# Constants of a relative attention: fp32 products replaced by three products of rounded and rest parts in 64-row halves, biases moved to the reads of the banks

**Profiler page.** How to read it: one execution, slowest core, us unless ns; L and a number is a source line. 1 busy time by engine, 2 the same in 40 slices (tenths; PEclk the granted TensorE clock), 3 DMA queues, 4 the chain that set the end, 5 groups by cost and what they waited for, 6 DMA issues and landing times. The chain is left out here.

```text
span 2984.0 us, 44686 instructions
## 1 busy us (share of the span) xinstructions
PE 2553.8 (86%) x16776; PEld 1466.0 (49%) x16776; DVE 1854.2 (62%) x3645; ACT 1308.9 (44%) x2520; POOL 448.2 (15%) x1172
## 2 busy tenths in 40 slices
PE   5678898898988578875876999999999999999567
PEld 4345566666665334434444555555555555555343
DVE  3645555555553578865775666666666666666444
ACT  0213444444444146662332555555555555555434
POOL 0233333333333212221000000000000000000000
PEclk9999999999999579996995999999999999999779
DMA  0370331132300232200000000000000000000000
GB/s 30 124 155 6 51 51 24 28 51 51 51 1 1 47 45 33 33 1 26 1 1 9 1 1 1 1 1 1 1 1 1 1 1 1 1 1 1 1 18 13
DMA packets 25405, 64.64 MB, mean 22 GB/s; under 512 B 12905, under 2 KB 13868, under 8 KB 20044
## 3 DMA queue, kind: packets, MB, share of 16 engines
q1 hardware_dynamic: 25196, 61.79, 10.6%
HBM read 30.13 MB, written 9.44 MB: 13 GB/s over the span
## 5 line engine op out<-in xcount | busy, mean ns | idle before, releaser
L1132 DVE TENSOR_REDUCE wide_part<-psum 128x1 f32<-128x512 f32 x1024 | 656.9, 683 | 104.6 <-PE psum L1115 99.0
L432 ACT ACTIVATE wide_probs<-psum 128x512 f32<-128x512 f32 x1024 | 528.6, 604 | 399.1 <-PE psum L1127 373.5
L399 PE MATMUL psum<-wide_probs,X 128*64 128x512 f32 x2048 | 495.7, 605 | 0.0
L959 DVE TENSOR_REDUCE relative_part<-psum 128x1 f32<-128x512 f32 x360 | 233.0, 686 | 119.0 <-PE psum L931 61.0
L1115 PE MATMUL psum<-XH,wide_QH 64*128 64x512 f32 x1024 | 240.8, 463 | 28.8 <-DVE wide_part L1132 28.1
L399 PEld LDWEIGHTS psum<-wide_probs,X 128*64 128x64 f32 x2048 | 124.2, 136 | 230.0 <-issue 148.8
L530 POOL TENSOR_TENSOR H<-H,wide_scaled 128x256 f32<-128x256 f32 x64 | 47.0, 734 | 1181.5 <-DVE wide_scaled L471 1181.5
L1123 PE MATMUL psum<-wide_QH,XH 64*128 64x512 f32 x512 | 201.4, 393 | 0.0
L1122 PE MATMUL psum<-wide_QH,XH 64*128 64x512 f32 x512 | 201.4, 393 | 0.0
L1126 PE MATMUL psum<-wide_QH,XL 64*128 64x512 f32 x512 | 200.7, 392 | 0.0
L1127 PE MATMUL psum<-wide_QH,XL 64*128 64x512 f32 x512 | 200.5, 392 | 0.0
(11 more groups left out here) (308 smaller groups left out, 5157.3 us busy)
## 6 DMA issues: line engine op xcount, KB each, us to landing
rel_L<-turned SPq DMA_DIRECT2D x32, 512.0 KB, 12.1
turned<-rconst_staged SPq DMA_DIRECT2D x32, 256.0 KB, 2.4
rel_Q<-rel_R SPq DMA_DIRECT2D x48, 128.0 KB, 5.5
rel_K<-rel_R SPq DMA_DIRECT2D x48, 128.0 KB, 6.3
causal_Q<-turned SPq DMA_DIRECT2D x42, 128.0 KB, 5.3
causal_K<-turned SPq DMA_DIRECT2D x18, 128.0 KB, 6.3
ids<-tokens_dram SPq DMA_DIRECT2D x1, 2048.0 KB
rconst_turn<-rel_turn_dram SPq DMA_DIRECT2D x1, 2048.0 KB, 10.5
```

Of the source, the lines that this page charges most:

```text
L399: last = nc.tensor.matmul(m.bank(O_BANK)[g * W:(g + 1) * W, seen:], ops.values_of(i.g, i.y * GROUP + r), probs[(i.cycle * GROUP + r) % AHE ...
L432: nc.scalar.activation(probs[n % AHEAD][:, seen:], m.bank(S0 + n % SBANKS)[:, seen:], ACT.Exp).then_inc(exp_done, 1)
L959: return nc.vector.tensor_reduce(out, bank, axis=AX.X, op=ALU.max)
L1132: ops.maximum = lambda i, r, bank, out: nc.vector.tensor_reduce(out, bank, axis=AX.X, op=ALU.max)
```

**Starting point.**

| what | value |
|---|---|
| median of three runs | 2987.33 us |
| the profiled execution, its span | 2985.76 us, 2984.0 us |
| mean granted TensorE clock | 0.946 (1.00 from 60 to 240 us) |
| stage of the change: its first loads issued, first instruction of TensorE, first matmul of the next stage | 88.97, 98.12, 195.44 us |
| landing of the load `rel_masks` that TensorE's first matmul and VectorE's addition to H wait for | 98.09 us |
| VectorE, first combined bank multiplied | 105.64 us |
| one copy of 2048 columns into a table on ScalarE, its rest on VectorE (steps 1 and 4) | 1.89, 2.29 us |
| share of the DMA engines from 125 to 136, 136 to 146, 146 to 156, 156 to 166, 166 to 176, 176 to 186 us | 0.56, 0.29, 0.72, 1.01, 1.00, 0.61 |
| all engines over the span: PE, DVE, ACT, POOL | 86%, 62%, 44%, 15% |

**Task.**

```python
x = (inputs - mu) / jnp.sqrt(var + LN_EPS) * ln_gamma + ln_beta
pe = positional_encoding(S, D)
q = (x @ Wq + bq).reshape(B, S, H, dh)
k = (x @ Wk + bk).reshape(B, S, H, dh)
v = (x @ Wv + bv).reshape(B, S, H, dh)
p = (pe @ Wpos).reshape(S, H, dh)
content_score = jnp.einsum('bshd,bthd->bhst', q + u_bias, k)
pos_score = rel_shift(jnp.einsum('bshd,thd->bhst', q + v_bias, p))
score = (content_score + pos_score) / np.sqrt(D).astype(np.float32)
attn = jax.nn.softmax(score, axis=-1)
ctx = jnp.einsum('bhst,bthd->bshd', attn, v).reshape(B, S, D)
return ctx @ Wout + bout
```

**Change tried.** The products over 66 rows in fp32 become products over 64 rows in fp32r: tokens and weights are each split into a rounded part and a rest, and three products (rounded with rounded, rounded with rest, rest with rounded) are summed in the bank. GpSimd writes each token's 64 channels twice side by side before the transpose, so that the transposed tokens stand on both halves of the 128 rows; one product takes the upper and another the lower half. ScalarE keeps the rounded part of the transposed tokens, VectorE takes the rest from the bank (a new operation in each step). Biases are added by the instructions that read the banks. The zeroing of operands goes from VectorE to GpSimd, ahead of its first addition; two constants that only the next stage reads are loaded last and waited for at the end; `bv` and `bout` get loads and semaphores of their own. The host lays out the weights to suit.

```diff
-    K, PER, NB, PAIRS = D + 2, BANK // P, N // BANK, 2
+    PER, NB, PAIRS = BANK // P, N // BANK, 2
+    TERMS = ((0, 0), (0, 1), (1, 0))
...
-        XT = [m.sbuf(f"{tag}_XT{k}", [K, BANK], F32, c) for k in range(2)]
-        products = [[m.sbuf(f"{tag}_products{p}{k}", [P, 2 * BANK], F32, c) for k in range(2)] for p in range(PAIRS)]
+        twice = m.sbuf(tag + "_twice", [P, BANK], F32, c)
+        XS = [[m.sbuf(f"{tag}_XS{k}{j}", [P, BANK], F32R, c) for k in range(2)] for j in range(2)]
+        summands = [[m.sbuf(f"{tag}_first{p}{k}", [P, BANK], F32, c) for k in range(2)] for p in range(PAIRS)]
+        second = [m.sbuf(f"{tag}_second{p}", [P, BANK], F32, c) for p in range(PAIRS)]
         staged = [[[m.sbuf(f"{tag}_staged{p}{r}{k}", [P, BANK], F32R, c) for k in range(2)] for r in range(2)] for p in range(PAIRS)]
...
+        by_head, places = staged[0][0][1][0:D, 0:PAIRS * P].bitcast(F32), staged[0][1][1][0:D, :].bitcast(F32)
+        by_bias = staged[1][0][1][0:D, 0:PAIRS].bitcast(F32)
...
+        LOADS = ((by_head, "rel_by_head"), (places, "rel_places"), (by_bias, "rel_by_bias"), (wqk[0][:], "rel_qk"),
+                 (wv[0][:], "rel_v"), (scale[:], "rel_scale"), (bias_qk[:], "rel_bias"))
 
         @block.sync
         def _(sp):
-            for tile, name in ((wqk[:], "rel_qk"), (wv[:], "rel_v"), (by_head[:], "rel_by_head"), (places[:], "rel_places"),
-                               (scale[:], "rel_scale"), (bout[:], "rel_bout"), (C[:], "rel_out"), (masks[:], "rel_masks")):
-                source = a[name].partition_broadcast(P) if name == "rel_bout" else a[name]
-                sp.dma_start(tile, source).then_inc(loaded, 16)
+            for tile, name in LOADS:
+                sp.dma_start(tile, a[name]).then_inc(loaded, 16)
             sp.dma_start(turn[:], a["rel_turn"]).then_inc(turn_in, 16)
+            sp.dma_start(bv[:], a["rel_bv"].partition_broadcast(P)).then_inc(bv_in, 16)
+            sp.dma_start(bout[:], a["rel_bout"].partition_broadcast(P)).then_inc(bout_in, 16)
             sp.dma_start(full[:], a["pe_table"]).then_inc(tables_in, 16)
+            for tile, name in ((C[:], "rel_out"), (masks[:], "rel_masks")):
+                sp.dma_start(tile, a[name]).then_inc(masks_in, 16)
...
         def _(pool):
+            def double(k):
+                if k:
+                    pool.wait_ge(transposed, k)
+                one = X[:, k * PER * D:(k + 1) * PER * D].rearrange("p (t d) -> p t d", t=PER)
+                nc.gpsimd.tensor_copy(twice[:].rearrange("p (t r d) -> p t r d", t=PER, r=2), bcast(one, [P, PER, 2, D], 2)).then_inc(doubled, 1)
+
+            double(0)
+            double(1)
             nc.gpsimd.memset(V[:, :, :, :, 16:17], 1.0)
             nc.gpsimd.memset(V[:, :, :, :, 17:32], 0.0)
+            for t in (Q[:], K0[:], *(t[:, S:] for t in L)):
+                last = nc.gpsimd.memset(t.bitcast(F32), 0.0)
+            last.then_inc(zeroed, 1)
+            pool.wait_ge(zeroed, 1)
+            for half in (0, D):
+                nc.gpsimd.memset(K0[half:half + 1, :].bitcast(F32), 1.0).then_inc(cleared, 1)
+            pool.wait_ge(cleared, 2)
             for k in range(NB):
+                if k + 2 < NB:
+                    double(k + 2)
                 for p in range(PAIRS):
-                    first, second = (products[p][k % 2][:, r * BANK:(r + 1) * BANK] for r in range(2))
+                    first = summands[p][k % 2]
                     pool.wait_ge(multiplied, 4 * k + 2 * (p + 1))
-                    nc.gpsimd.tensor_tensor(first, first, second, ALU.add).then_inc(summed, 1)
+                    nc.gpsimd.tensor_tensor(first[:], first[:], second[p][:], ALU.add).then_inc(summed, 1)
                 pool.wait_ge(summed, 2 * (k + 1))
                 pool.wait_ge(rounded_L, 2 * (k + 1))
-                nc.gpsimd.tensor_tensor(staged[1][1][k % 2][:], products[1][k % 2][:, 0:BANK],
+                nc.gpsimd.tensor_tensor(staged[1][1][k % 2][:], summands[1][k % 2][:],
                                         staged[1][0][k % 2][:].bitcast(F32), ALU.subtract).then_inc(split_L[1], 1)
 
         @block.tensor
         def _(pe):
-            pe.wait_ge(loaded, 16 * 8)
-            for h in range(4):
-                last = nc.tensor.matmul(m.bank(7)[0:K, h * P:(h + 1) * P], by_head[:, h * K:(h + 1) * K],
-                                        places[:, h * P:(h + 1) * P], start=True, stop=True)
+            pe.wait_ge(loaded, 16 * len(LOADS))
+            for n in range(2 * PAIRS):
+                own, pair = slice(n * P, (n + 1) * P), n // 2
+                nc.tensor.matmul(m.bank(7)[:, own], by_head[:, pair * P:(pair + 1) * P], places[:, own], start=True, stop=True)
+                last = nc.tensor.matmul(m.bank(6)[:, n:n + 1], places[:, own], by_bias[:, pair:pair + 1], start=True, stop=True)
             last.then_inc(combined, 1)
             for k in range(NB + 1):
                 if k < NB:
+                    pe.wait_ge(doubled, k + 1)
                     if k >= 2:
-                        pe.wait_ge(copied, k - 1)
+                        pe.wait_ge(split_X, k - 1)
                     if k == 1:
-                        pe.wait_ge(comb_kept, PAIRS)
+                        pe.wait_ge(comb_rest, 1)
                     for j in range(PER):
-                        t = k * PER + j
-                        last = nc.tensor.transpose(m.bank(7 * (k % 2))[0:D, j * P:(j + 1) * P], X[:, t * D:(t + 1) * D], m.ident[:])
+                        last = nc.tensor.transpose(m.bank(7 * (k % 2))[:, j * P:(j + 1) * P], twice[:, j * P:(j + 1) * P], m.ident[:])
                     last.then_inc(transposed, 1)
                 k -= 1
                 if k < 0:
                     continue
-                pe.wait_ge(ones_in, 2)
-                pe.wait_ge(copied, k + 1)
+                pe.wait_ge(weighed, 5)
+                pe.wait_ge(comb_rest, 1)
+                pe.wait_ge(split_X, k + 1)
                 if k:
                     pe.wait_ge(split_R, k)
-                nc.tensor.matmul(m.bank(1), wqk[:], XT[k % 2][:], start=True, stop=True).then_inc(made_R, 1)
-                pe.wait_ge(comb_kept, PAIRS)
-                for p in range(PAIRS):
+                xs, upper, lower = XS[k % 2], slice(0, D), slice(D, P)
+                for first in (0, 1):
                     if k:
-                        pe.wait_ge(multiplied, 4 * (k - 1) + 2 * (p + 1))
-                    for r in range(2):
-                        n = 2 * p + r
-                        nc.tensor.matmul(m.bank(2 + n), comb[:, n * P:(n + 1) * P], XT[k % 2][:], start=True,
-                                         stop=True).then_inc(made, 1)
+                        pe.wait_ge(multiplied, 4 * (k - 1) + 1 + 2 * first)
+                    for j, (w, x) in enumerate(TERMS):
+                        left = wqk[1 + w][upper, :] if first == 0 else comb[w][upper, P:2 * P]
+                        right = comb[w][lower, 2 * first * P:(2 * first + 1) * P]
+                        one = nc.tensor.matmul(m.bank(1 if first == 0 else 3), left, xs[x][upper, :], start=j == 0, stop=j == 2)
+                        other = nc.tensor.matmul(m.bank(2 + 2 * first), right, xs[x][lower, :], start=j == 0, stop=j == 2)
+                    one.then_inc((made_R, made)[first], 1)
+                    other.then_inc(made, 1)
                 if k:
+                    pe.wait_ge(multiplied, 4 * k)
                     pe.wait_ge(kept_v, k)
-                for j in range(PER):
-                    last = nc.tensor.matmul(m.bank(6)[:, j * D:(j + 1) * D], XT[k % 2][:, j * P:(j + 1) * P], wv[:],
-                                            start=True, stop=True)
+                for j, (w, x) in enumerate(TERMS):
+                    last = nc.tensor.matmul(m.bank(5), comb[w][upper, 3 * P:], xs[x][upper, :], start=j == 0, stop=j == 2)
+                    if j == 2:
+                        last.then_inc(made, 1)
+                    for t in range(j * PER // 3, (j + 1) * PER // 3):
+                        for i, (v, y) in enumerate(TERMS):
+                            last = nc.tensor.matmul(m.bank(6)[:, t * D:(t + 1) * D], xs[y][lower, t * P:(t + 1) * P], wv[1 + v][lower, :],
+                                                    start=i == 0, stop=i == 2)
                 last.then_inc(valued, 1)
...
             act.wait_ge(combined, 1)
-            for p in range(PAIRS):
-                own = slice(p * 2 * P, (p + 1) * 2 * P)
-                nc.scalar.activation(comb[:, own].rearrange("k (s h d) -> k s h d", s=2, h=2),
-                                     m.bank(7)[0:K, own].rearrange("k (h s d) -> k s h d", h=2, s=2), ACT.Copy).then_inc(comb_kept, 1)
+            nc.scalar.activation(comb[0][:], m.bank(7), ACT.Copy).then_inc(comb_kept, 1)
+            nc.scalar.activation(bias[:], m.bank(6)[:, 0:4], ACT.Copy).then_inc(comb_kept, 1)
             for k in range(NB + 1):
                 if k < NB:
```

(113 more changed lines are left out.)

**Estimate beforehand.** TensorE was taken to pace the stage, then a VectorE chain, then transfers; first load about 3.5 us earlier plus about 4 at the end gave 7 to 8 us off, so 2979.5 us, range 2973 to 2986.

**Effect.** New time over old: 0.9976, so close to no change.

The kernel after the change takes 2982.09 us (median of 18 runs, 2976.94 to 2986.85) against 2989.30 us for the kernel before in the same rounds (18 runs); the ratio is 0.9976 with a 95% interval of [0.9969, 0.9983], which is 5 to 9 us faster. In the two profiled executions the span goes from 2984.0 to 2981.0 us. The stage itself gains more: the first matmul of the next stage goes from 195.45 to 185.37 us, 10.1 us earlier.

What follows compares the result with a forecast made beforehand.

Steps and rivals of the forecast that it cites:

- The pace goes from TensorE to VectorE's chain: Stage of the constants: the step's pace passes to a chain through VectorE, GpSimd and ScalarE, about 8.2 us against 10.99.
- the steps with a table: Steps one and four: table work, 1.9 us on ScalarE and 2.3 on VectorE, formerly hidden under TensorE, now lies on the chain.
- Paired row halves: TensorE in the stage: single passes in paired row halves replace fp32 products, leaving about half a step's work.
- The first product some 3 us earlier: Stage start: first product some 3 us earlier, but the start stays about put because adding bout waits behind the 2 MB table.
- The transfers bind the second half: After the first operand load: ScalarE's seventh step waits for a store landing 26.6 us later, DMA engines full; this stays.
- The two sizes around it: Around the store wait: first operand load about 3.5 us earlier, and the last two steps after it gain about 4 us.
- Passes through to the end: After the stage: its gain of 7 to 8 us reaches the kernel's end, since the next stage starts only after it.
- The way to the other side: First step: GpSimd's zeroing (over 9 us) and doubling, plus VectorE work, could cancel later gains: about 2988 us; slower: 0.07.

**Why the prediction was right, and where two of its errors cancelled.**

The forecast was 2979.5 us, 7 to 8 us faster; measured is 2982.09 us, 7.2 us faster (ratio 0.9976, [0.9969, 0.9983]). Of the 2.6 us between the two times, 2.0 are the kernel before, which took 2989.30 us beside it and 2987.33 when the forecast was made.

**The main cause.** Before the change TensorE set the pace of the stage with 10.99 us per step of 512 tokens. With single-pass products of rounded and rest parts, two side by side, its work fits under a ring through VectorE, GpSimd and ScalarE of 7.28 us per step, and the next stage begins at 185.37 instead of 195.45 us. This needs two parts of the change at once. With the new products but VectorE's zeroing put back, the next stage began at 193.31 us, and with the old start put back as well at 195.19, and neither kernel was faster than the one before (ratios 0.9996 and 1.0006). With the old products but the new start and the zeroing on GpSimd it began at 189.92, and the step stayed at 10.99 us. So of the 10.1 us, 7.9 hang on the zeroing having left VectorE and another 1.9 on the start, once the products are short; while TensorE set the pace, the zeroing cost nothing. Read the other way, the new start gives 5.5 us even with the old products, and the new products add 4.6 (for the whole kernel, 4.2 and then 7.2 us, the two intervals overlap). They add them behind the store that ScalarE waits for: from its landing to the next stage it is 12.2 us in the changed kernel, 18.2 us with the old products and either start.

**The pace goes from TensorE to VectorE's chain: right, the size was off.** The forecast was 8.2 us per step; it is 7.28. Its operations alone add up to 7.4 to 7.6 us, and handovers of 0.6 to 0.8 us were put on top. In the trace the operations follow each other more closely than their lengths say: VectorE's reads of the banks start every 0.66 us (126.61, 127.27, 127.93 us) and were counted at 0.69 to 0.75, and ScalarE's copy starts 0.53 us after the start of a rounding that lasts 0.63. So there was next to nothing to add. That the steps with a table pay for it was right: 13.2 and 11.1 us, though 2.1 us of the first are GpSimd's zeroing, as that step took 11.1 us with the zeroing back on VectorE.

**"Paired row halves" take most of TensorE's work away: right in kind, and worth less than it looks.** About half a step's work was to remain; an undisturbed step still takes TensorE 6.4 us (133.83 to 140.21 us) of the former 10.99. With all products on one row half TensorE needed 10.14 us per step, and the stage lost 3.1 of its 10.1 us. The page "TensorE: Matmul & The Clock Gate" of the Trainium skill says in "Part 3: Packing small matmuls — row/col tiling" that products in different row groups run at the same time. The trace agrees: two products of 512 columns start together at 127.60 us.

**The first product some 3 us earlier: right for TensorE's first instruction, wrong for the first product of a step.** TensorE began 3.5 us earlier (94.61 against 98.12), but the step's first product only 0.84 us earlier (101.01 against 101.85). The products that combine the weights took 3.5 us instead of 1.9, and the transposes ahead of the step 2.9 instead of 1.8, as the second set of four waited 0.74 us for GpSimd's doubling. With the old products and nearly the same order of loads it started 5.55 us earlier. The first multiplied bank stayed about where it was, as forecast (106.09 against 105.64), because the addition of bout comes ahead of it.

**The transfers bind the second half: right.** The store that ScalarE waits for landed 26.7 us after the first operand load, forecast 26.6. With that wait of 15.0 us removed by giving the last two steps free tiles, the next stage began only 3.4 us earlier, although the last part was made 10 us before it: the DMA engines were full until 180 us. The two sizes around it were off: the first load came 4.3 us earlier, not 3.5, and the rest of the stage shortened by 5.8 us, not 4. The forecast sum of 7 to 8 us for the stage was 2.5 us short.

**"Passes through to the end": this step failed.** The 10.1 us did not all arrive. Both traces do the same instructions after the stage, so they can be laid side by side. Products of the next stage that wait for VectorE, in TensorE's timeline before and after:

```profile
243.76 0.50 PE L928 MATMUL psum<-rel_K,rel_Q 64*128 64x512 f32 x2 [0.67 <-DVE relative_part L960]
...
247.23 0.50 PE L928 MATMUL psum<-rel_K,rel_Q 64*128 64x512 f32 x2 [0.63 <-DVE relative_part L960]
...
257.00 0.29 PE L992 MATMUL psum<-rel_Q,rel_K 64*128 64x126 f32 x1 [1.02 <-DVE relative_part L959]
```

```profile
233.95 0.50 PE L983 MATMUL psum<-rel_K,rel_Q 64*128 64x512 f32 x2 [0.67 <-DVE relative_part L1015]
...
237.76 0.79 PE L983 MATMUL psum<-rel_K,rel_Q 64*128 64x512 f32 x2 [0.63 <-DVE relative_part L1015]
...
249.72 0.29 PE L1047 MATMUL psum<-rel_Q,rel_K 64*128 64x126 f32 x1 [1.02 <-DVE relative_part L1014]
```

The lead is 9.81 us at the first and 7.28 at the last; the one between them takes 0.50 us before and 0.79 after, behind the same wait. In this stretch the granted clock of the kernel after fell (windows, columns: stretch, length, busy time of PE, PEld, DVE, ACT and POOL, granted clock, DMA share, GB/s):

```profile
230.00:235.00 5.00, 4.10 (x37) 3.53 (x37) 3.40 (x11) 2.24 (x5) 4.09 (x16) 1.00 0.00 0
235.00:240.00 5.00, 3.23 (x19) 2.90 (x19) 3.40 (x12) 0.00 (x0) 0.00 (x0) 0.58 0.00 0
240.00:250.00 10.00, 8.98 (x64) 5.55 (x62) 5.46 (x10) 4.24 (x8) 0.00 (x0) 0.87 0.01 2
```

where the kernel before shows 1.00 throughout from 235 to 260 us. The lead goes on shrinking later in these two executions, for a reason that stays open (in the wide attention, where 2.2 us are lost, both show a clock of 1.00): it is 7.2 us at the loads of the causal attention (987.79 against 980.60), 5.3 at the first scores of the wide attention (1632.3 against 1627.0) and 3.1 at its last (2793.4 against 2790.3). The places are read from one execution each, and the medians, 7.2 us apart, do not show this later loss. In the next stage up to the last of these products, the loss differs from kernel to kernel, from 0.1 us (with free tiles for the last two steps) to 6.4 us (the new products with the old start and zeroing). That the level of the clock is what takes the 2.5 us between the first and the last of them is read from the traces, not from a run that changes the clock alone. Why it falls where it does is open: filling TensorE's idle 20 us at the stage's end with products left the clock at 0.50. So the forecast of the total came out close by luck: a stage gain that was summed 2.5 us too low met a loss of some 3 us that was not in the sum.

**The way to the other side** (GpSimd's zeroing and doubling delay the first step) did show in part: GpSimd's first sum began at 109.78 us, though its two inputs were ready by 107.5, which made the first step 2.1 us longer than with the zeroing on VectorE, but the fixed transfers of the second half did not eat the rest.

**What to carry to other kernels.**

When a change takes the pace from one engine, price everything that stands on the engine that gets it: a zeroing that was free under a busy TensorE lengthened one step from 7.3 to 16.2 us under the new products, and that decided over nearly the whole gain here. Moving it shortened no step of the old products, and the new products with the new start, but without moving it, were worth 2.1 us of the stage instead of 10.1. Removing a wait for a store frees only what the queue behind it leaves: 15.0 us of waiting were worth 3.4. A gain in an early stage is to be checked against the same instructions further on before it is added to the total.

**What the runs showed of the hardware that was not expected.**

The granted clock of 1.00 that the page shows for the kernel before up to 240 us is not what TensorE ran at. The same products of the next stage, before at a shown 1.00 (196 to 234 us) and after at a shown 0.50 (186 to 224 us), groups by line and form:

```profile
L928 PE MATMUL psum<-rel_K,rel_Q 64*128 64x512 f32 x28 | 11.1, 778 | 11.4 <-DVE relative_part L959 7.0 <-DVE relative_part L960 4.4
```

```profile
L983 PE MATMUL psum<-rel_K,rel_Q 64*128 64x512 f32 x28 | 11.1, 779 | 11.4 <-DVE relative_part L1014 7.0 <-DVE relative_part L1015 4.4
```

They take the same time, so the kernel before ran at the lower level (1.2 GHz) there too. It did so already in the stage of the change, amid 88 us in which TensorE had no gap: its four transposes of a step take 1.06 us (134.09 us), near the 1.11 us of the kernel after at a shown 0.52 (126.55 us) and far from the 0.66 us at 1.00 (114.98 us). In the kernel after, pairs of 512 columns follow each other every 0.43 us where 0.50 is shown (120.8 to 122.5 us), and every 0.24 us where 1.00 is shown (123.25 us); early in the stage the shown 1.00 does not hold there either, with 0.43 us from pair to pair (101.6 to 103.7 us). The page "TensorE: Matmul & The Clock Gate" of the Trainium skill gives, in "Wait — 56ns, not 53.3ns?", 426.7 and 215.7 ns between products of 512 columns at the two levels, and the trace agrees at the lower level (0.43 us) and is a little slower at the upper (0.24 us). Continuous work did not raise the clock in three kernels: before (88 us of fp32 products), with all products on one row half (0.43 us from product to product at 152 to 157 us), and with 48 products filled in (granted 0.50). Inside the stage of the kernel after, TensorE waited for VectorE or GpSimd in every undisturbed step all the same, so there the ring and not its clock set the pace.
